# Four-layer block on one core: the scan's C values from a transfer and 16 transposes, two PSUM banks exchanged in local attention

## The chip, the cores and the metric

The kernel runs on one core of a Trainium2 chip. The metric is device time in microseconds of one launch, lower being better. The engines are named as in the profile: PE is TensorE (PEld its weight loads), DVE is VectorE, ACT is ScalarE, POOL is GpSimd, SP is SyncE, which here only issues transfers. Each engine runs its own list of instructions in order and meets the others through semaphores only.

## What is computed

Sixteen sequences of 256 tokens with 128 channels go through four layers, each wrapped as `x = x + layernorm(layer(layernorm(x)))`: multi-head attention, a two-layer local-attention block with gated feed-forward, a state-space scan, and a gated feed-forward. Two places matter here.

```
# local attention, per layer: project, normalise q and k, rotate, attend in windows, add
qkv = h @ wqkv;  q, k = l2norm(q) * qs, l2norm(k) * ksc;  q, k = rotary_xpos(q, k)
x = x + local_attention(q, k, v) @ wo
...
# scan: xb is [B, 256, 256], 16 states per channel
x_dbl = xb @ W_x
dt_low, Bm, Cm = jnp.split(x_dbl, [DT_RANK, DT_RANK + D_STATE], axis=-1)
dt = softplus(dt_low @ W_dt + b_dt)
h = h * exp(A * dt_t[..., None]) + (x_t * dt_t)[..., None] * B_t[:, None, :]
y = einsum('bdn,bn->bd', h, C_t)
```

## The kernel before

The program is a chain of stages with a barrier between them: load and statistics, attention, twice local attention with its feed-forward, the projections in front of the scan, the scan, the last feed-forward. Within a stage each engine's order is written out by hand by a `step` function whose calls are shifted against each other, so that several tiles are in flight.

**Local attention** (`window_attention`, called once per layer) works on 32 tiles T of 128 tokens. PSUM has eight banks of 512 columns. Bank QBANK = 5 takes the projection to q, bank QBANK + 1 = 6 that to k. The first 128 columns of bank 6, called YBANK, also take the transposed stream of a later tile (`turn_stream`, L961). The first 128 columns of bank 5 also take the output product of an earlier tile (`out_project`, L1033). Around the change the engines do this, for the step of tile T:

- DVE in its second half step: `norm` of tile T+2 (L889, twice 512 columns, q from bank 5 and then k from bank 6, each raising `qk_ready`), `cosines` of q (L896), `shift` of tile T+3 (L875, L876, which copy the transposed stream out of YBANK and raise `hT_ready`), `residual` of tile T-2 (L932, which reads the output product and raises `y_ready`), and then the rest of its list: evacuation (L925), statistics (L938), `invert` (L919), and `move` of the next scores (L913).
- PE in its second half step: rotated queries or keys turned (L984), `turn_stream` of tile T+3, `out_project` of tile T-2, and then, as the next tile begins, `scores` (L997), which waits for the keys that ACT copies (L827), and `project_qk` and `project_v` (L965).
- `turn_stream` waits until both normalisations of tile T+2 have left their banks. `out_project` has that same wait. `project_qk` waits for `shift` of its own tile and for an earlier `residual`, before both of its products.

**The scan** (second half of `state_space`) works on 16 sequences i, and for each on 8 pairs k of states. POOL makes the inputs (L1500) from broadcast rows of B in the DRAM tensor `m_bc_rows`, ACT the decays (L1544), DVE runs the recurrence (L1592) and, for the odd k, multiplies with broadcast rows of C (L1598). For the even k PE turns the states (L1646), ACT weighs them with a per-partition value of C from the tile CT, `m_c_turned` (L1558, into WT, `m_weighed`), and PE turns them back (L1656). CT holds, for every sequence, both 128-token halves and all 16 states, the value of C by token: 128 x 512. PE computes it at the start of the stage as 64 products of 16 columns, 128 recorded instructions (L1631), and ACT copies it out of PSUM (L1552) ahead of its first weighing. PE's first turning (L1646) waits for that copy. SP issues the broadcast transfers, two of B rows (L1477) for one of C rows (L1482), in the order of use; a row buffer's second transfer waits until its first was consumed. POOL may run four inputs ahead.

`m_bc_rows` was written by the stage before, in an order of states by which row n of B or C lies at n * 256 for B and at 16 * 256 + n * 256 for C.

## Time and profile before

| what | us |
|---|---|
| median of 3 runs | 1996.74 |
| lowest and highest | 1989.34, 1997.27 |
| the profiled execution | 2007.9 |
| its span, first to last instruction | 2006.1 |
| busy: PE, DVE | 1625.5 (81%), 1572.5 (78%) |
| busy: ACT, POOL | 1441.7 (72%), 1165.9 (58%) |

Local attention of layer 0 takes about 503 to 845 us of the span, that of layer 1 about 960 to 1290, the scan 1462 to 1890. A row of the timeline merges neighbouring instructions of one line and gives start, length from the first start to the last end, and in brackets the idle time before and what ended it. The granted clock of TensorE is a share of 2.4 GHz: 1.00 is that, 0.50 is 1.2 GHz.

### The profile page before, as it was taken

To read this page: it belongs to the slowest core of one execution; us is meant where nothing else is said; L and a number is where in the kernel's file an instruction comes from. 1 tells how busy PE (TensorE), PEld (TensorE's weight loads), DVE (VectorE), ACT (ScalarE), POOL (GpSimd) and SP (SyncE) were. 2 spreads that over 40 slices of the span, in tenths; PEclk is the share of its full clock that TensorE was granted. 3 is DMA by queue.
4 is the path that set the end of the run, shared out by engine and by line. 5 is a ranking of instruction groups with operands and counts; after the bars stand their busy time and mean duration, and the time that the engine had idled before them with its cause. 6 is when DMAs were issued, how large, how long until landed. Compare 5 with 4: busy or idle time off the path is not lost. (4 is left out here: it accounts for less than half of the span.)

```text
span 2006.1 us, 45171 instructions
## 1 busy us (share of the span) xinstructions
PE 1625.5 (81%) x12300; PEld 1223.1 (61%) x12300; DVE 1572.5 (78%) x4356; ACT 1441.7 (72%) x4477; POOL 1165.9 (58%) x1700
## 2 busy tenths in 40 slices
PE   2888888894699999997899999894986777777576
PEld 2666666663366666675566666683675565565465
DVE  4887777777699999744899999466739999999744
ACT  2997788887477777643777777546858888888645
POOL 1665555565577777542677777521038888888501
PEclk9998898997799999988899999897969989989888
DMA  5100000000000000000000000000034444444001
GB/s 163 26 2 2 1 2 2 1 1 2 1 2 0 0 0 0 1 1 0 1 1 0 0 0 0 1 1 2 8 105 129 126 126 126 125 125 126 22 12 42
DMA packets 47319, 64.54 MB, mean 32 GB/s; under 512 B 8916, under 2 KB 21184, under 8 KB 47040
## 3 DMA queue, kind: packets, MB, share of 16 engines
q1 hardware_dynamic: 47168, 62.93, 11.2%
q14 instruction: 106, 0.87, 0.1%
q8 instruction: 45, 0.74, 0.1%
HBM read 60.29 MB, written 2.62 MB: 31 GB/s over the span
## 5 line engine op out<-in xcount | busy, mean ns | idle before, releaser
L785 POOL TENSOR_SCALAR w_probs<-w_probs,w_sum 128x192 f32<-128x192 f32 (+1 forms) x512 | 253.1, 515 | 183.5 <-DVE w_sum L919 182.3
L467 POOL TENSOR_SCALAR a_probs<-a_probs,a_sum 128x256 f32<-128x256 f32 x512 | 243.4, 497 | 175.3 <-DVE a_sum L569 175.2
L1500 POOL TENSOR_TENSOR Y<-m_b_rows,m_du 128x1024 f32<-128x1024 f32 x128 | 300.8, 2365 | 68.8 <-PE ps L1666 36.5
L836 ACT ACTIVATE w_probs<-w_scores,w_min 128x192 f32<-128x192 f32 (+1 forms) x512 | 212.1, 417 | 105.7 <-DVE w_min L913 104.8
L508 ACT ACTIVATE a_probs<-a_scores,a_min 128x256 f32<-128x256 f32 x512 | 253.7, 501 | 23.0 <-DVE a_min L563 22.9
L1544 ACT ACTIVATE ps<-m_dt,m_A 128x255 f32 (+1 forms) x512 | 217.4, 471 | 30.3 <-DVE Y L1592 30.0
L563 DVE CUSTOM_DVE_ANT_0 a_scores<-ps,a_dist 128x256 f32<-128x256 f32 x512 | 186.4, 420 | 62.2 <-PE ps L647 36.4
L775 POOL TENSOR_TENSOR w_rs<-w_qk,w_xpos 128x256 f32<-128x256 f32 x256 | 207.4, 840 | 33.0 <-DVE w_qk L889 30.4
L965 PE MATMUL ps<-w_qkv,w_hT 128*128 128x512 f32 x384 | 196.0, 647 | 3.9 <-DVE w_hT L876 3.9
L1666 PE MATMUL ps<-Y,ident 128*128 128x256 f32 x512 | 136.4, 413 | 55.1 <-DVE Y L1598 55.1
L1592 DVE TENSOR_TENSOR_SCAN Y<-ps,Y 128x1024 f32<-128x1024 f32 x64 | 145.8, 2279 | 19.9 <-ACT ps L1544 19.7
L658 PE MATMUL ps<-ident,a_probs 128*128 128x128 f32 x1024 | 151.1, 287 | 11.6 <-POOL a_probs L467 5.3
L1592 DVE TENSOR_TENSOR_SCAN ps<-ps,Y 128x1024 f32<-128x1024 f32 x64 | 145.9, 2279 | 2.6 <-ACT ps L1544 2.4
L1666 PEld LDWEIGHTS ps<-Y,ident 128*128 128x128 f32 x512 | 98.5, 203 | 78.1 <-DVE Y L1598 42.0
L913 DVE CUSTOM_DVE_ANT_0 w_scores<-ps,w_mask 128x192 f32<-128x192 f32 (+1 forms) x512 | 135.1, 320 | 14.1 <-issue 5.4
L658 PEld LDWEIGHTS ps<-ident,a_probs 128*128 128x128 f32 x1024 | 120.0, 147 | 29.7 <-POOL a_probs L467 8.8
L1558 ACT ACTIVATE m_weighed<-ps,m_c_turned 128x256 f32<-128x256 f32 x256 | 106.7, 467 | 31.5 <-issue 20.4
L965 PEld LDWEIGHTS ps<-w_qkv,w_hT 128*128 128x128 f32 x384 | 71.7, 201 | 81.2 <-issue 72.6
L997 PE MATMUL ps<-w_kT,w_qT 64*128 64x192 f32 (+1 forms) x1024 | 106.3, 326 | 12.5 <-ACT w_kT L827 11.1
L1646 PE MATMUL ps<-ident,Y 128*128 128x128 f32 x512 | 86.2, 293 | 35.0 <-ACT m_weighed L1558 18.8
L1022 PE MATMUL ps<-w_probsT,w_v 128*64 128x128 f32 x1536 | 112.1, 281 | 2.4 <-DVE w_probsT L925 2.4
L1008 PEld LDWEIGHTS ps<-ident,w_probs 128*128 128x128 f32 x768 | 89.5, 141 | 36.0 <-issue 29.7
(204 smaller groups left out, 4168.7 us busy)
## 6 DMA issues: line engine op xcount, KB each, us to landing
m_b_rows<-m_bc_rows SPq DMA_DIRECT2D x128, 256.0 KB, 4.3
m_c_rows<-m_bc_rows SPq DMA_DIRECT2D x64, 256.0 KB, 3.2
X<-in_x SPq DMA_DIRECT2D x4, 512.0 KB, 6.7
out_x<-X SPq DMA_DIRECT2D x8, 256.0 KB, 2.6
w_qkv<-in_wqkv SPq DMA_DIRECT2D x2, 768.0 KB, 4.5
a_copies_in<-in_copies SPq DMA_DIRECT2D x1, 1024.0 KB, 6.2
g_w<-in_w SPq DMA_DIRECT2D x2, 341.0 KB
a_rope<-in_rope SPq DMA_DIRECT2D x1, 512.0 KB, 3.9
```

Source lines behind the costliest of these rows:

```text
L467: e.tensor_scalar(pr, pr, SM[:, u, 4 * q + j:4 * q + j + 1], 1.0, ALU.mult, ALU.mult).then_inc(S["n_ready"], 1)
L508: e.activation(PR[:, q % 4, j, :], SBS[:, q % 2, j, :], ACT.Exp, scale=-1.0, bias=MN[:, u, 4 * q + j:4 * q + j + 1], accum_out=SM[:, u, 4 ...
L563: e.tensor_tensor_reduce(SBS[:, q % 2, j, :], ps[:, SBANK + j % 2, j // 2 * SEQ:(j // 2 + 1) * SEQ], dist[:, quads[q][1], :], 2.0 ** (-8.0 ...
L658: ins = e.transpose(ps[:, TBANK + half, at:at + P], PR[:, q % 4, j, kb * P:(kb + 1) * P], ident[:, :])
L775: e.tensor_tensor(dst[:, :, x, :], src[:, :, 1 - x, :], tab[:, x, :].unsqueeze(1).to_broadcast([P, FH, FD // 2]), ALU.mult)\
L785: e.tensor_scalar(pr, pr, SM[:, m, s, j:j + 1], 1.0, ALU.mult, ALU.mult).then_inc(S["n_ready"], 1)
L836: e.activation(PR[:, t, s, j, to:to + n], SBS[:, s, j, 0:n], ACT.Exp, scale=-1.0, bias=MN[:, m, s, j:j + 1], accum_out=SM[:, m, s, j:j + 1 ...
L965: return e.matmul(ps[:, QBANK + n, :], hT[:, m // 2, at:at + P], wqkv[:, n * INNER:(n + 1) * INNER], start=True, stop=True)
L1500: e.tensor_tensor(HB[:, k % NH, :, :, :], BB[:, k, :, :].unsqueeze(2).to_broadcast([P, PN, CH, SEQ]), DU[:, m, :, :].unsqueeze(1).to_broad ...
L1544: e.activation(decay(k)[:, at + 1:at + SEQ], DT[:, ch, bass.ds(i, 1), 1:SEQ].rearrange("p a s -> p (a s)"), ACT.Exp, scale=A[:, ch, n:n + ...
L1592: e.tensor_tensor_scan(h, decay(k), hb, 0.0, ALU.mult, ALU.add).then_inc(R["h_ready"], 1)
L1666: ins = e.matmul(ps[:, ABANK, ch * SEQ:(ch + 1) * SEQ], ident[:, :], HB[:, k % NH, n, ch, :], start=(k == VECTOR[0] and n == 0 and ch == 0 ...
```

## The change

In local attention the transposed stream moves from bank 6 to bank 5 (YBANK = 5), and the output product from bank 5 to bank 6 (a new name ZBANK = 6). With that, `turn_stream` waits for the q normalisation of the previous tile only, and `project_qk` waits for the earlier `residual` before its k product only. No instruction is added or taken away.

In the scan the 64 products are gone. SP issues two transfers first, each of 128 KB: the C rows of eight sequences from `m_bc_rows` to 16 partitions of WT, which is not in use yet. PE waits for both and turns the 32 x 2048 block in 16 transposes into the same PSUM bank, in the layout that CT had.

```
--- before.py
+++ after.py
@@ -717,7 +717,7 @@
                 KEYS = [P, 192]
 
 
-                SBANK, TBANK, OBANK, QBANK, YBANK, VBANK = 0, 2, 4, 5, 6, 7
+                SBANK, TBANK, OBANK, QBANK, YBANK, ZBANK, VBANK = 0, 2, 4, 5, 5, 6, 7
 
 
 
@@ -929,7 +929,7 @@
                             if s == 1:
                                 e.wait_ge(S["o_psum"], T + 1)
                                 r = bass.ds(T, 1)
-                                e.tensor_tensor(flat(Y[:, r, :]), ps[:, QBANK, 0:P], flat(Y[:, r, :]), ALU.add).then_inc(S["y_ready"], 1)
+                                e.tensor_tensor(flat(Y[:, r, :]), ps[:, ZBANK, 0:P], flat(Y[:, r, :]), ALU.add).then_inc(S["y_ready"], 1)
 
                         def half_stats(T, m, s):
                             if s == 1:
@@ -957,7 +957,7 @@
 
                         def turn_stream(T, m):
                             e.wait_ge(S["yg_ready"], T + 1)
-                            past(e, S["qk_ready"], 2 * T)
+                            past(e, S["qk_ready"], 2 * T - 1)
                             e.transpose(ps[:, YBANK, 0:P], yg[:, m % 2, :], ident[:, :]).then_inc(S["yT_psum"], 1)
 
                         def project(T, m, n):
@@ -966,8 +966,9 @@
 
                         def project_qk(T, m):
                             e.wait_ge(S["hT_ready"], 2 * T + 2)
-                            past(e, S["y_ready"], T - 4)
                             for n in range(2):
+                                if n == 1:
+                                    past(e, S["y_ready"], T - 4)
                                 project(T, m, n).then_inc(S["qk_psum"], 1)
 
                         def project_v(T, m):
@@ -1030,7 +1031,7 @@
                                 if not isinstance(T, int) or T + 5 <= NT:
                                     e.wait_ge(S["qk_ready"], 2 * (T + 5))
                                 for c4 in range(NC):
-                                    ins = e.matmul(ps[:, QBANK, 0:P], OT[:, m % 2, c4, :], wo[:, c4, :], start=(c4 == 0), stop=(c4 == NC - 1))
+                                    ins = e.matmul(ps[:, ZBANK, 0:P], OT[:, m % 2, c4, :], wo[:, c4, :], start=(c4 == 0), stop=(c4 == NC - 1))
                                 ins.then_inc(S["o_psum"], 1)
 
                         def step(pair, prep):
@@ -1419,6 +1420,7 @@
                 names2 = ("a_ready zeroed abs exp ln dt_ready du_ready da_ready dbx_ready h_ready hc_vector hc_used "
                           "ct_psum ct_ready t_psum wt_ready wt_used skip_ready g_ready o_psum z_ready stat").split()
                 R = {n: sem("s_" + n) for n in names2}
+                rows_in = sem("s_rows_in")
                 b_in = [sem(f"s_b_in_{k}") for k in range(NPC)]
                 c_in = [sem(f"s_c_in_{v}") for v in range(NV)]
 
@@ -1470,6 +1472,10 @@
                 with nc.Block() as block:
                     @block.sync
                     def _(e):
+                        for x in range(2):
+                            e.dma_start(WT[x * NST:(x + 1) * NST, :, :, :].rearrange("n a t s -> n (a t s)").rearrange("n (b s) -> n b s", s=SEQ),
+                                        bc_rows[x * (BATCH // 2):(x + 1) * (BATCH // 2), NST * SEQ:].rearrange("b (n s) -> n b s", s=SEQ))\
+                             .then_inc(rows_in, 16)
                         for i in range(BATCH):
                             for k in range(NPC):
                                 past(e, R["dbx_ready"], (i - 1) * NPC + k + 1)
@@ -1481,6 +1487,7 @@
                                     past(e, R["hc_vector"], (i - 1) * NV + v + 1)
                                     e.dma_start(CB[:, v, :, :].rearrange("p n s -> p (n s)"),
                                                 bc_rows[i:i + 1, NST * SEQ + at:NST * SEQ + at + PN * SEQ].to_broadcast([P, PN * SEQ])).then_inc(c_in[v], 16)
+                        e.wait_ge(rows_in, 32)
                         for semaphore in b_in + c_in:
                             e.wait_ge(semaphore, 16 * BATCH)
 
@@ -1624,12 +1631,12 @@
 
                     @block.tensor
                     def _(e):
-                        for i in range(BATCH):
-                            for t in range(TPB):
-                                at = (i * TPB + t) * NST
-                                for ch in range(CH):
-                                    ins = e.matmul(ps[:, TBANK, at:at + NST], U[:, ch, i, t * P:(t + 1) * P], Wx[:, ch, DTR + NST:], start=(ch == 0),
-                                                   stop=(ch == CH - 1))
+
+                        e.wait_ge(rows_in, 32)
+                        rows_c = WT[0:2 * NST, :, :, :].rearrange("n a t s -> n (a t s)")
+                        out = ps[:, TBANK, :].rearrange("p (x b n) -> p b x n", x=2, n=NST)
+                        for b in range(BATCH // 2 * TPB):
+                            ins = e.transpose(out[:, b, :, :], rows_c[:, b * P:(b + 1) * P], ident[0:2 * NST, 0:2 * NST])
                         ins.then_inc(R["ct_psum"], 1)
 
                         def turn(s):
```

PE in the loop of local attention, from the turned keys' end over the tile boundary. The names in brackets are those under which the semaphores' hardware numbers were first used: `a_low_ready` is `qk_ready`, `x_linked` `yg_ready`, `a_stat_done` `y_ready`, `x_rstd` `hT_ready`, `a_z_psum` `oT_ready` here. Before:

```order
L147 REGISTER_ALU [waits x_linked]
L961 MATMUL ps<-ident,w_yg 128x128 [waits a_low_ready]
L1033 MATMUL ps<-w_wo,w_oT 128x128 [waits a_low_ready,a_stat_done,a_z_psum]
L1033 MATMUL ps<-w_wo,w_oT 128x128 x3
L147 REGISTER_ALU [waits a_s_psum]
L997 MATMUL ps<-w_kT,w_qT 128x128 [waits a_p_ready]
L997 MATMUL ps<-w_kT,w_qT 128x128 x3
L968 REGISTER_ALU
L965 MATMUL ps<-w_qkv,w_hT 128x512 [waits a_stat_done,x_rstd]
L965 MATMUL ps<-w_qkv,w_hT 128x512
```

and now:

```order
L147 ISA [waits x_linked]
L961 MATMUL ps<-ident,w_yg 128x128 [waits a_low_ready]
L1034 MATMUL ps<-w_wo,w_oT 128x128 [waits a_low_ready,a_stat_done,a_z_psum]
L1034 MATMUL ps<-w_wo,w_oT 128x128 x3
L147 REGISTER_ALU [waits a_s_psum]
L998 MATMUL ps<-w_kT,w_qT 128x128 [waits a_p_ready]
L998 MATMUL ps<-w_kT,w_qT 128x128 x3
L968 REGISTER_ALU
L965 MATMUL ps<-w_qkv,w_hT 128x512 [waits x_rstd]
L965 MATMUL ps<-w_qkv,w_hT 128x512 [waits a_stat_done]
```

The instructions and their order are the same; the wait for `y_ready` went from the first to the second L965, and the lower count for which L961 waits does not show in a row.

PE at the start of the scan, before:

```order
L1625 UNCONDITIONAL_BRANCH [waits barrier_Pool_Activation_PE_DVE_SP_release]
L1631 MATMUL ps<-m_wx,m_u 128x16 x64
L1646 MATMUL ps<-ident,Y 128x128 [waits a_n_ready,a_stat_done]
L1646 MATMUL ps<-ident,Y 128x128 x3
L1646 MATMUL ps<-ident,Y 128x128 [waits n0_normed_1]
L1646 MATMUL ps<-ident,Y 128x128 x3
```

and now:

```order
L1632 UNCONDITIONAL_BRANCH [waits barrier_Pool_Activation_PE_DVE_SP_release]
L1639 MATMUL ps<-ident,m_weighed 128x2x16 [waits n0_added_0]
L1639 MATMUL ps<-ident,m_weighed 128x2x16 x15
L1653 MATMUL ps<-ident,Y 128x128 [waits a_n_ready,a_stat_done]
L1653 MATMUL ps<-ident,Y 128x128 x3
L1653 MATMUL ps<-ident,Y 128x128 [waits n0_normed_1]
L1653 MATMUL ps<-ident,Y 128x128 x3
```

64 products became 16 transposes that wait for the transfers; the first turning follows as it did.

SP at the start of the scan, before:

```order
L1267 UNCONDITIONAL_BRANCH
L1471 UNCONDITIONAL_BRANCH
L1477 DMA m_b_rows<-m_bc_rows 128x512 x2
L1482 DMA m_c_rows<-m_bc_rows 128x512
L1477 DMA m_b_rows<-m_bc_rows 128x512 x2
```

and now:

```order
L1268 UNCONDITIONAL_BRANCH
L1473 UNCONDITIONAL_BRANCH
L1476 DMA m_weighed<-m_bc_rows 16x8x256 x2
L1483 DMA m_b_rows<-m_bc_rows 128x512 x2
L1488 DMA m_c_rows<-m_bc_rows 128x512
L1483 DMA m_b_rows<-m_bc_rows 128x512 x2
```

Two transfers into `m_weighed` stand ahead of all broadcast rows.

## Rows read from the trace of the kernel before

**Rows 1.** Busy time by stretch: us, then each engine's busy us, clock, DMA share, GB/s.

```profile
560.00:850.00 290.00, 275.66 (x2193) 194.74 (x2193) 262.82 (x876) 224.69 (x795) 201.77 (x340) 1.00 0.00 1
...
1600.00:1900.00 300.00, 214.14 (x1223) 169.05 (x1221) 280.44 (x208) 244.72 (x602) 245.19 (x144) 0.94 0.39 111
```

**Rows 2.** Timeline of the scan's start: start, us, engine, line, [idle before <- what ended it].

```profile
1462.62 27.46 PE L1631 MATMUL ps<-m_wx,m_u 128*128 128x16 f32 x128 [1.27 <-PEq L1267]
...
1467.15 1.41 POOL L1493 TENSOR_TENSOR m_du<-m_dt,m_u 128x256 f32<-128x256 f32 x2 [84.92 <-DVE m_dt L1583]
...
1468.65 9.73 POOL L1500 TENSOR_TENSOR Y<-m_b_rows,m_du 128x1024 f32<-128x1024 f32 x4
...
1490.12 0.60 ACT L1552 ACTIVATE m_c_turned<-ps 128x512 f32<-128x512 f32 x1 [15.37 <-PE ps L1631]
...
1493.71 2.29 DVE L1592 TENSOR_TENSOR_SCAN Y<-ps,Y 128x1024 f32<-128x1024 f32 x1 [16.28 <-ACT ps L1544]
...
1494.16 2.35 POOL L1500 TENSOR_TENSOR Y<-m_b_rows,m_du 128x1024 f32<-128x1024 f32 x1 [15.78 <-PE ps L1646]
```

**Rows 3.** Stretches of 4 us around the scan's start, same columns as rows 1.

```profile
1459.00:1463.00 4.00, 1.85 (x6) 1.11 (x7) 0.07 (x1) 2.09 (x5) 0.00 (x0) 0.69 0.03 8
1463.00:1467.00 4.00, 4.00 (x20) 4.00 (x20) 0.62 (x1) 3.21 (x6) 0.00 (x0) 0.50 0.67 120
...
1495.00:1499.00 4.00, 4.00 (x18) 3.25 (x16) 3.29 (x2) 3.94 (x9) 2.93 (x2) 0.61 0.00 0
```

**Rows 4.** DMA issues of the whole span: tiles, count, KB each, median us to landing.

```profile
m_b_rows<-m_bc_rows SPq DMA_DIRECT2D x128, 256.0 KB, 4.3
...
m_bc_rows<-m_dl SPq DMA_DIRECT2D x16, 32.0 KB, 1.5
```

**Rows 5.** One microsecond of the first broadcast transfers, same columns as rows 1.

```profile
1465.00:1466.00 1.00, 1.00 (x6) 1.00 (x7) 0.00 (x0) 0.94 (x3) 0.00 (x0) 0.50 1.06 162
```

**Rows 6.** Who ended the waits of DVE at the residual (L932), whole span: us, times.

```profile
  PE ps L1033: 32.8, 62
```

**Rows 7.** Timeline of two neighbouring tiles in the steady local attention of layer 0.

```profile
706.12 0.33 PE L961 MATMUL ps<-ident,w_yg 128*128 128x128 f32 x1 [0.44 <-DVE w_qk L889]
...
706.28 1.06 PE L1033 MATMUL ps<-w_wo,w_oT 128*128 128x128 f32 x8
...
706.88 0.59 ACT L827 ACTIVATE w_kT<-ps 128x512 f32<-128x512 f32 x1
...
707.50 0.29 DVE L932 TENSOR_TENSOR Y<-ps,Y 128x128 f32 x1 [0.16 <-PE ps L1033]
...
707.60 0.71 PE L997 MATMUL ps<-w_kT,w_qT 64*128 64x128 f32 x8 [0.25 <-ACT w_kT L827]
...
708.49 0.29 DVE L913 CUSTOM_DVE_ANT_0 w_scores<-ps,w_mask 128x128 f32<-128x128 f32 x1
...
716.36 1.06 PE L1033 MATMUL ps<-w_wo,w_oT 128*128 128x128 f32 x8
...
717.57 0.29 DVE L932 TENSOR_TENSOR Y<-ps,Y 128x128 f32 x1 [0.40 <-PE ps L1033]
```

**Rows 8.** Timeline of the pipeline's fill in layer 0, second tile.

```profile
516.49 0.90 DVE L896 TENSOR_TENSOR w_rc<-w_qk,w_xpos 128x512 f32<-128x512 f32 x1
...
516.72 0.45 PE L961 MATMUL ps<-ident,w_yg 128*128 128x128 f32 x1 [4.06 <-DVE w_qk L889]
...
517.32 0.27 DVE L875 COPY w_hT<-ps 64x128 f32<-64x128 f32 x1
```

**Rows 9.** Timeline of DVE in the scan: the skip step (L1605), once per sequence.

```profile
1615.68 0.84 DVE L1605 SCALAR_TENSOR_TENSOR m_gt<-m_u,m_D,ps 128x256 f32<-128x256 f32 x2
...
1642.34 0.87 DVE L1605 SCALAR_TENSOR_TENSOR m_gt<-m_u,m_D,ps 128x256 f32<-128x256 f32 x2 [0.52 <-PE ps L1656]
...
1667.62 0.85 DVE L1605 SCALAR_TENSOR_TENSOR m_gt<-m_u,m_D,ps 128x256 f32<-128x256 f32 x2
...
1692.03 0.84 DVE L1605 SCALAR_TENSOR_TENSOR m_gt<-m_u,m_D,ps 128x256 f32<-128x256 f32 x2
```

More of the change, by code:

```diff
@@ L717, in window_attention @@
                 KEYS = [P, 192]
-                SBANK, TBANK, OBANK, QBANK, YBANK, VBANK = 0, 2, 4, 5, 6, 7
+                SBANK, TBANK, OBANK, QBANK, YBANK, ZBANK, VBANK = 0, 2, 4, 5, 5, 6, 7
                 def chunk(s, j):
@@ L931, in residual @@
                                 r = bass.ds(T, 1)
-                                e.tensor_tensor(flat(Y[:, r, :]), ps[:, QBANK, 0:P], flat(Y[:, r, :]), ALU.add).then_inc(S["y_ready"], 1)
+                                e.tensor_tensor(flat(Y[:, r, :]), ps[:, ZBANK, 0:P], flat(Y[:, r, :]), ALU.add).then_inc(S["y_ready"], 1)
                         def half_stats(T, m, s):
@@ L959, in turn_stream @@
                             e.wait_ge(S["yg_ready"], T + 1)
-                            past(e, S["qk_ready"], 2 * T)
+                            past(e, S["qk_ready"], 2 * T - 1)
                             e.transpose(ps[:, YBANK, 0:P], yg[:, m % 2, :], ident[:, :]).then_inc(S["yT_psum"], 1)
@@ L968, in project_qk @@
                             e.wait_ge(S["hT_ready"], 2 * T + 2)
-                            past(e, S["y_ready"], T - 4)
                             for n in range(2):
+                                if n == 1:
+                                    past(e, S["y_ready"], T - 4)
                                 project(T, m, n).then_inc(S["qk_psum"], 1)
@@ L1032, in out_project @@
                                 for c4 in range(NC):
-                                    ins = e.matmul(ps[:, QBANK, 0:P], OT[:, m % 2, c4, :], wo[:, c4, :], start=(c4 == 0), stop=(c4 == NC - 1))
+                                    ins = e.matmul(ps[:, ZBANK, 0:P], OT[:, m % 2, c4, :], wo[:, c4, :], start=(c4 == 0), stop=(c4 == NC - 1))
                                 ins.then_inc(S["o_psum"], 1)
@@ L1421, in state_space @@
                 R = {n: sem("s_" + n) for n in names2}
+                rows_in = sem("s_rows_in")
                 b_in = [sem(f"s_b_in_{k}") for k in range(NPC)]
@@ L1472, in _ @@
                     def _(e):
+                        for x in range(2):
+                            e.dma_start(WT[x * NST:(x + 1) * NST, :, :, :].rearrange("n a t s -> n (a t s)").rearrange("n (b s) -> n b s", s=SEQ),
+                                        bc_rows[x * (BATCH // 2):(x + 1) * (BATCH // 2), NST * SEQ:].rearrange("b (n s) -> n b s", s=SEQ))\
+                             .then_inc(rows_in, 16)
                         for i in range(BATCH):
@@ L1483, in _ @@
                                                 bc_rows[i:i + 1, NST * SEQ + at:NST * SEQ + at + PN * SEQ].to_broadcast([P, PN * SEQ])).then_inc(c_in[v], 16)
+                        e.wait_ge(rows_in, 32)
                         for semaphore in b_in + c_in:
@@ L1626, in _ @@
                     def _(e):
-                        for i in range(BATCH):
-                            for t in range(TPB):
-                                at = (i * TPB + t) * NST
-                                for ch in range(CH):
-                                    ins = e.matmul(ps[:, TBANK, at:at + NST], U[:, ch, i, t * P:(t + 1) * P], Wx[:, ch, DTR + NST:], start=(ch == 0),
-                                                   stop=(ch == CH - 1))
+                        e.wait_ge(rows_in, 32)
+                        rows_c = WT[0:2 * NST, :, :, :].rearrange("n a t s -> n (a t s)")
+                        out = ps[:, TBANK, :].rearrange("p (x b n) -> p b x n", x=2, n=NST)
+                        for b in range(BATCH // 2 * TPB):
+                            ins = e.transpose(out[:, b, :, :], rows_c[:, b * P:(b + 1) * P], ident[0:2 * NST, 0:2 * NST])
                         ins.then_inc(R["ct_psum"], 1)
```

## The prediction

> **What bounds the kernel now.** I read the busy time by stretch first, to see which engine has no room in each stage that the change touches. In the steady local attention PE is busy for 275.7 of 290 us and DVE for 262.8; in the scan DVE is busy for 280.4 of 300 us and PE for 214.1 [rows 1]. So a gain in local attention has to shorten PE's list or a wait on PE's path, and a gain in the steady scan would have to come from DVE, which the change leaves alone there. Then I read the timeline at the places where the edits stand, and looked for who waits and who comes last.
>
> At the start of the scan one thing stands out. PE computes the C tile from 1462.62 on, for 27.46 us. ACT has nothing to do from 1474.75 to 1490.12 (15.37 us) and is released by that product; DVE is idle for 16.28 us before its scan at 1493.71, and POOL for 15.78 before its input at 1494.16 [rows 2]. All three engines that drive the scan stand still together, behind one piece of PE work. That is time on the path of the program.
>
> **The scan's edit: what goes.** With the 64 products gone, what ACT needs at 1474.75 is the two transfers, 16 transposes and its own copy.
>
> The transfers: 128 KB each, first in SP's list, so they start at about 1462.6, where the stage begins. No row shows this pattern (16 partitions, 1 KB pieces). Lower bound: the 32 KB transfers of the stage before, also in 1 KB pieces, land in 1.5 us. Upper bound: eight of these one after the other, for the 256 KB of both, 8 x 1.5 = 12.0 us. The 256 KB of a broadcast land in 4.3 us [rows 4]. I take 4.3 plus 0.4 for the second issue, since it is the same amount of data from the same tensor at the same moment: landed at 1467.3.
>
> The transposes: the 128 recorded instructions of 16 columns took 27.46 us, 0.21 us each [rows 2]. 16 of them at that pace are 3.4 us. So the tile is in PSUM at 1467.3 + 3.4 = 1470.7, and ACT comes for it at 1474.75: a margin of 4.0 us, which hides transfers and transposes. At the lower bound the margin is 7 us, at the upper one (1474.6 + 3.4 = 1478.0) the tile is 3.3 us late.
>
> What is late next: with ACT's wait of 15.37 gone, DVE keeps 16.28 - 15.37 = 0.9 us of its idle time and POOL 0.4, so neither takes over as the bound. The whole 15.4 us come off.
>
> **The scan's edit: what is added.** Two issues stand ahead of every broadcast row in SP's list. Moved past them are the B rows, for which POOL waits, and the C rows, for which DVE waits. The first B row lands at about 1462.6 + 4.3 = 1466.9, but POOL starts only at 1468.65, when its own m_du (from 1467.15, 1.41 us) is ready [rows 2, 4]: 1.75 us of cover. Two issues cost about 0.9 us, and 256 KB at the 162 GB/s that the first transfers reach [rows 5] 1.6 us, partly the same time. That is 1.6 to 2.5 us against 1.75: 0 to 0.8 us. I take 0, as the issue of the second overlaps the first one's bytes. At the upper bound of the transfers the first B row would land at 1462.6 + 12.0 + 4.3 = 1478.9, 10.3 us after POOL wants it; that is the end of the range here.
>
> The clock: the granted level falls to 0.50 (1.2 GHz) as PE drains the stage before, stays at 0.50 through the products although PE was busy all the time, and begins to rise between 1495 and 1499, with the scan's own work [rows 3]. So the removed work did not buy a faster clock, and its absence costs none by these rows. The Trainium skill, TensorE: Matmul & The Clock Gate, Part 1, says that sustained activity is what releases the throttle. By that rule alone, 27 us without a pause would have brought the high level, and taking them away would lose it; this trace does not agree, as the 0.50 throughout shows.
>
> The few partitions: the Trainium skill, SBUF — State Buffer, section on the DMA port swizzle, says that partitions 0 to 15 reach only 4 of 16 ports and gives 104 GB/s for them. By its figure, as an estimate, the 256 KB would take 2.5 us on the wire, longer than spread over all ports, and no run here shows it yet; the sum would stay as it is.
>
> **Local attention.** DVE waits 32.8 us in 62 places at the residual for the output product [rows 6], which looks like the prize. Reading neighbouring tiles shows two kinds. In the odd kind PE stands 0.44 us before the transposed stream at 706.12, until DVE's second normalisation is out; then the output product runs from 706.28 to 707.34, and the residual starts at 707.50 after a wait of 0.16. In the even kind PE comes late by its own work: the output product starts at 716.36 with nothing waited for, and the residual waits 0.40 [rows 7]. The new wait for q alone changes nothing in the even kind. In the odd kind the transpose slips into PE's idle time, and the output product, which still waits for both normalisations, starts at 706.12 instead of 706.28. DVE gains 0.16 us. But its next meeting with PE is the scores, and these start at 707.60 because ACT's keys (706.88 + 0.59) end then; DVE reads them from 708.49 on, right behind their end at 708.31. So the 0.16 becomes idle time there. PE itself gains nothing, as it waits for the same keys. Price: 0. Best case, if DVE were the bound after all: 16 odd tiles in each of 2 layers x 0.16 = 5.1 us.
>
> In the fill the transpose at 516.72 waited 4.06 us, and would start one normalisation earlier. Yet DVE reads it only at 517.32, behind its cosines (516.49 + 0.90) [rows 8]. Those cover the transpose before and after: 0. The wait of the k product for the residual is one that PE never meets, as the residual is over at 707.79 and the projections follow the scores that end at 708.31 [rows 7]: 0. A loss here would need an added instruction, and none is added.
>
> **Sum.** 2007.9 (the profiled execution) - 15.4 - 0 = 1992.5. That execution lies 11.2 us above the median of the three runs, 1996.74; the gap at the scan's start is fixed work, so I take the same 15.4 off the median: 1981.3.
>
> **Rivals.**
> 1. Local attention gives its 5.1 us too: 1976.2. For it speaks that DVE is 91% busy there; against it that the wait reappears at the scores. Chance 0.12.
> 2. The row transfers are slow and hold up the broadcast rows: 15.4 - 10.3 = 5.1 us gained, 1991.6. The many 1 KB pieces speak for it; the 1.5 us for 32 of them, latency included, against it. Chance 0.10.
> 3. The C tile was not what ACT waited for, and another release stands close behind: no change, 1996.7. The three idle times of 15.4 to 16.3 us that end in one chain speak against it. Chance 0.04.
> 4. Slower: PE now stands idle ahead of the scan and the scan runs its sequences at the lower clock. A sequence takes 24.41 us undisturbed (1667.62 to 1692.03) and 26.66 with a stretch of lower clock in it (1615.68 to 1642.34) [rows 9]: 2.25 us each. The gain is used up from 15.4 / 2.25 = 7 more such sequences; all 16 would give 1981.3 + 36 = 2017. Against it speaks that the clock came back within a few us of the scan's first turnings after having been low for 30 us. Chance 0.04.
>
> The forecast itself gets 0.70. The disturbed sequences come and go, and the three runs before spread over 7.9 us.
>
> **Range and chances.** The range reaches from below rival 1, 1973, to rival 2, 1991. A measurement of this kernel can tell 0.5% from no change, 10 us. The forecast's 15.4 us are more than that by 5, so I count 0.05 of its 0.70 as within 0.5%. Faster: 0.65 + 0.12 = 0.77. Same: 0.05 + 0.10 + 0.04 = 0.19. Slower: 0.04.
>
> **What would show it.** In the profile after: the two transfers land before 1468; 16 transposes end before ACT's copy of the tile, which starts right behind a decay (no wait on PE); POOL's first input starts within 1 us of where it did, after m_du; DVE's idle time before its third scan is about 1 us instead of 16.28. In local attention, PE's wait before the transposed stream in the odd tiles moves to the output product, the residual's wait goes there and stays 0.4 in the even ones, and two tiles still take the same time. I am wrong if ACT still waits several us before its copy, if POOL waits for B rows, if two tiles of local attention get shorter, or if the clock of the scan stays at 0.50 beyond its first sequence.

## The result, and the profile after

The changed kernel takes 1990.93 us (median of 20 executions, 1985.25 to 1994.92), the kernel before 1995.97 us measured beside it (20 executions, 1989.34 to 2005.24). The ratio is 0.9974, with a 95% interval of 0.9962 to 0.9986: 5.0 us faster, where 15.4 were forecast. The interval does not reach 1, but the gain is below the 0.5% that the prediction took as the least that a measurement can tell.

The two profiled executions differ by more: 1994.92 us with a span of 1993.1, against 2007.9 and 2006.1. The 13.0 us between the spans, cut at the first instruction of each stage and, in the scan, at DVE's skip steps:

| Stretch, us | before | after | difference |
|---|---|---|---|
| ahead of local attention, layer 0 (code untouched) | 503.3 | 500.5 | -2.8 |
| local attention of layer 0 | 350.2 | 353.0 | +2.8 |
| FFN of layer 0 | 79.0 | 80.1 | +1.1 |
| local attention of layer 1 | 352.0 | 353.6 | +1.6 |
| FFN of layer 1 and the scan's products | 178.2 | 176.1 | -2.1 |
| scan, from the clearing of its PSUM bank to the first skip | 54.5 | 39.1 | -15.4 |
| scan, first skip to last | 371.3 | 374.0 | +2.7 |
| the rest | 117.6 | 116.7 | -0.9 |

The scan's start gives what was forecast, to the tenth. Nearly everything else moves as well, in stages that the edit does not touch too. That is what the experiments have to explain.

**The scan's start.** Timeline of the changed kernel (start, us, engine, line, tiles, and the idle time before it); the rows answer to [rows 2]:

```profile
1463.26 0.80 SPq L1476 DMA_DIRECT2D m_weighed<-m_bc_rows  x2
...
1467.21 1.91 PE L1639 MATMUL ps<-ident,m_weighed 32*128 32x32 f32 x16 [5.18 <-DMA m_weighed<-m_bc_rows]
...
1467.83 1.41 POOL L1500 TENSOR_TENSOR m_du<-m_dt,m_u 128x256 f32<-128x256 f32 x2 [84.57 <-DVE m_dt L1590]
...
1469.32 9.70 POOL L1507 TENSOR_TENSOR Y<-m_b_rows,m_du 128x1024 f32<-128x1024 f32 x4
...
1475.35 0.57 ACT L1559 ACTIVATE m_c_turned<-ps 128x512 f32<-128x512 f32 x1
...
1475.98 1.11 PE L1653 MATMUL ps<-ident,Y 128*128 128x128 f32 x4 [6.86 <-ACT m_c_turned L1559]
...
1478.91 2.29 DVE L1599 TENSOR_TENSOR_SCAN Y<-ps,Y 128x1024 f32<-128x1024 f32 x1 [0.84 <-ACT ps L1551]
...
1479.36 2.35 POOL L1507 TENSOR_TENSOR Y<-m_b_rows,m_du 128x1024 f32<-128x1024 f32 x1 [0.34 <-PE ps L1653]
```

The copy of the C tile at 1475.35 has no wait left. PE is now the one that stands idle, for 5.18 us until the rows land and for 6.86 us until the copy is made. DVE's idle time before its third scan is 0.84 us instead of 16.28, POOL's 0.34 instead of 15.78, and POOL's first product starts right behind m_du, so the B rows did not come late. The transfers, in the row of DMA issues (count, KB each, median us to landing), which answers to [rows 4]:

```profile
m_weighed<-m_bc_rows SPq DMA_DIRECT2D x2, 128.0 KB, 3.3
```

And the clock, in stretches of 4 us (length, busy us of PE, PEld, DVE, ACT, POOL, then granted clock, DMA share, GB/s), beside [rows 3]:

```profile
1462.00:1466.00 4.00, 0.03 (x1) 0.00 (x0) 0.07 (x1) 3.47 (x7) 0.00 (x0) 0.84 0.42 82
1466.00:1470.00 4.00, 1.91 (x16) 1.78 (x16) 0.83 (x2) 3.06 (x6) 2.09 (x3) 0.50 1.02 161
1470.00:1474.00 4.00, 0.00 (x0) 0.00 (x0) 4.00 (x2) 2.98 (x8) 4.00 (x2) 0.50 0.99 299
...
1478.00:1482.00 4.00, 3.90 (x12) 3.34 (x13) 2.54 (x3) 3.47 (x10) 3.38 (x2) 0.53 0.80 268
1482.00:1486.00 4.00, 2.40 (x20) 2.06 (x19) 3.35 (x3) 3.87 (x10) 2.37 (x2) 1.00 0.08 29
```

The level of 0.50 (1.2 GHz) ends about 19 us after the stage began, where it lasted more than 30 us before. The C tile took 1.91 us of PE in it instead of 27.46; the rest of PE's work there is the scan's first turnings.

**Local attention.** The steady part of layer 0 and of the scan, same columns, beside [rows 1], and the wait that answers to [rows 6] (us, times, longest):

```profile
560.00:850.00 290.00, 276.97 (x2193) 195.84 (x2193) 262.96 (x876) 224.80 (x795) 201.68 (x340) 1.00 0.00 1
1600.00:1900.00 300.00, 203.76 (x1168) 160.44 (x1168) 279.90 (x242) 241.39 (x594) 239.03 (x141) 0.93 0.39 106
```

```profile
DVE Y L932 <- PE ps L1034: 28.6, 36, 3.6
```

The wait for the output product goes from 62 places to 36 and gives 4.2 us, and PE and DVE are as busy in the 290 us as they were. The timeline of the two tiles of [rows 7] shows why nothing comes of it:

```profile
705.59 0.33 PE L961 MATMUL ps<-ident,w_yg 128*128 128x128 f32 x1
...
706.28 1.13 PE L1034 MATMUL ps<-w_wo,w_oT 128*128 128x128 f32 x8 [0.36 <-DVE w_qk L889]
...
706.95 0.59 ACT L827 ACTIVATE w_kT<-ps 128x512 f32<-128x512 f32 x1
...
707.56 0.29 DVE L932 TENSOR_TENSOR Y<-ps,Y 128x128 f32 x1
707.67 0.71 PE L998 MATMUL ps<-w_kT,w_qT 64*128 64x128 f32 x8 [0.27 <-ACT w_kT L827]
...
717.65 0.29 DVE L932 TENSOR_TENSOR Y<-ps,Y 128x128 f32 x1 [0.40 <-PE ps L1034]
```

In the odd tile the transpose slips in ahead of the wait, the output product waits for the second normalisation in its stead, and the scores wait for ACT's keys. The even tile keeps its 0.40. Two tiles take 20.06 us, as before.

### The profile page after: what moved, and what is told of

It reads as the page before. It is cut to its first block and busy times, and to the rows that moved or that the text cites. A ratio compares the mean times of both kernels' runs of the same rounds, so it can differ in the third digit from the quotient of the medians.

```text
span 1993.1 us, 44907 instructions
## 1 busy us (share of the span) xinstructions
PE 1605.1 (81%) x12188; PEld 1201.1 (60%) x12188; DVE 1572.7 (79%) x4356; ACT 1441.4 (72%) x4477; POOL 1163.8 (58%) x1700
## 5 line engine op out<-in xcount | busy, mean ns | idle before, releaser
L965 PE MATMUL ps<-w_qkv,w_hT 128*128 128x512 f32 x384 | 199.9, 658 | 5.1 <-DVE w_hT L876 5.1
L913 DVE CUSTOM_DVE_ANT_0 w_scores<-ps,w_mask 128x192 f32<-128x192 f32 (+1 forms) x512 | 135.0, 319 | 15.5 <-issue 5.7
L965 PEld LDWEIGHTS ps<-w_qkv,w_hT 128*128 128x128 f32 x384 | 72.5, 203 | 83.7 <-issue 74.1
```

The costliest lines, as they stand in the source:

```text
L965: return e.matmul(ps[:, QBANK + n, :], hT[:, m // 2, at:at + P], wqkv[:, n * INNER:(n + 1) * INNER], start=True, stop=True)
```

## The experiments

**The theory**: the scan's edit gives its 15.4 us in every execution, and the local edit or the clock takes some of it. **The rivals**: the scan's gain is given back later in the scan; or nothing is taken, and the first measurement caught the kernel before in short executions. They ran on four chips; the kernels of one group ran on one chip and share its executions of the kernel before, whose median stands with the group. A ratio compares all executions of the two kernels and is not exactly that of the two medians.

**One part at a time** (before: 2002.11 us). The scan's edit alone leaves these lines of the change out; the local edit alone consists of them. Beside them ran the kernel before and the changed kernel, unaltered.

```diff
-                SBANK, TBANK, OBANK, QBANK, YBANK, VBANK = 0, 2, 4, 5, 6, 7
+                SBANK, TBANK, OBANK, QBANK, YBANK, ZBANK, VBANK = 0, 2, 4, 5, 5, 6, 7
...
-                            past(e, S["qk_ready"], 2 * T)
+                            past(e, S["qk_ready"], 2 * T - 1)
...
-                            past(e, S["y_ready"], T - 4)
                             for n in range(2):
+                                if n == 1:
+                                    past(e, S["y_ready"], T - 4)
```

> The scan's edit alone; local attention as before. Theory A (local attention costs time): the trace of after shows the scan's start 15.5 us shorter, and the two local-attention stages 2.8 and 1.6 us longer than before (503.3 to 853.5 against 500.5 to 853.5, and 932.5 to 1284.5 against 933.6 to 1287.2), so without that edit the time is 10 to 15 us below before, ratio 0.993 to 0.995. Theory B (the clock): the scan's earlier start changes where the stretches of 1.2 GHz fall, and they give back most of the 15.4 us in a typical execution; then this kernel is as fast as after, ratio 0.997 to 0.998.

Measured: 1987.56 us, ratio 0.9936 (0.9913 to 0.9958).

> The local-attention edit alone; the scan computes its C tile as before. Theory A: slower than before by 5 to 10 us, ratio 1.003 to 1.005. Theory B: no difference, ratio within 0.001 of 1. In both the steady pair of tiles takes 20.06 us as before, and the output product waits 0.4 us for DVE where the transposed stream did.

Measured: 2005.4 us, ratio 1.0025 (1.0001 to 1.0048).

> The kernel before, unchanged, for a second trace of it. Its profiled execution was 2007.9 us, 11 above its median. Theory B: a typical trace has a shorter scan than that one (449.4 us from its first instruction to the next stage's), by fewer sequences of the scan with stretches at 1.2 GHz. Theory A: the scan is as long, and the local-attention stages are shorter than 350 and 352 us.

Measured: 2003.27 us, ratio 1.0008 (0.9988 to 1.0028).

> The changed kernel, unchanged, for a second trace of it. Theory A: local-attention stages again 353 us and 353.6 us. Theory B: these lengths vary with the clock in the pipeline's fill, and come out near 350 in some executions; the scan lies between 434 and 440 us.

Measured: 1988.07 us, ratio 0.9932 (0.9908 to 0.9956).

What follows: the same changed kernel that was 0.26% faster in the first measurement is 0.68% faster here, and the intervals do not meet. The scan's edit takes 15.7 us off before (2003.27 to 1987.56) and 17.3 us off the local edit (2005.4 to 1988.07). So its 15.4 us do arrive. In the traces its first skip comes 39.1 us after the stage's start instead of 54.5, and the whole scan to the last skip falls from 422.0 to 407.8 us.

The local edit gives nothing and may cost something. Its trace, beside that of the kernel before, has a longer layer 0. First and last start of the clearing that begins each local attention (L761) and each FFN (L1091, before L1090); first the local edit alone:

```profile
L761 POOL MEMSET w_probs<- x2: 3511/3511/3511, 499.5 to 932.6; 128x4096 f32 x2
```

```profile
L1091 POOL MEMSET g_hg<- x2: 1377/1377/1377, 852.5 to 1284.3; 114x1536 f32 x2
```

and then the kernel before, run beside it:

```profile
L761 POOL MEMSET w_probs<- x2: 3511/3511/3511, 502.0 to 931.2; 128x4096 f32 x2
```

```profile
L1090 POOL MEMSET g_hg<- x2: 1377/1377/1377, 852.2 to 1283.3; 114x1536 f32 x2
```

Layer 0 takes 353.0 us with the edit and 350.2 without, although two steady tiles take 20.06 us in both. The difference is in the fill. Stretches of 4 us, 8 and 40 to 48 us after the stage began, columns as above, with the local edit alone:

```profile
507.50:511.50 4.00, 0.99 (x2) 0.00 (x0) 1.78 (x3) 1.53 (x5) 0.00 (x0) 0.93 0.00 0
539.50:543.50 4.00, 2.11 (x17) 1.49 (x13) 3.78 (x13) 2.93 (x12) 3.57 (x6) 0.83 0.02 6
543.50:547.50 4.00, 4.00 (x7) 1.80 (x6) 3.01 (x10) 2.18 (x10) 3.72 (x6) 0.50 0.00 0
```

and at the same distance in the kernel before:

```profile
510.00:514.00 4.00, 1.41 (x2) 0.00 (x0) 1.39 (x2) 1.56 (x5) 0.00 (x0) 0.50 0.00 0
542.00:546.00 4.00, 2.11 (x22) 1.38 (x19) 3.94 (x15) 3.17 (x12) 3.57 (x7) 1.00 0.03 6
546.00:550.00 4.00, 4.00 (x22) 2.28 (x22) 3.71 (x14) 2.98 (x11) 4.00 (x6) 1.00 0.00 0
```

In the first of these traces the clock rises early and falls to 0.50 (1.2 GHz) again by 543.5, where PE is busy for the whole 4 us with 7 matmuls recorded in it against 22. The work behind it comes later by that.

This path is not the edit's own. A later run, the kernel before with products of zeros added in the scan (e6_fill_before), has local attention unchanged, and its layer 0 takes 353.1 us. The stretches at the same distances from its start at 495.8:

```profile
503.80:507.80 4.00, 0.94 (x2) 0.00 (x0) 1.83 (x3) 1.49 (x5) 0.00 (x0) 0.93 0.00 0
535.80:539.80 4.00, 2.12 (x16) 1.49 (x13) 3.72 (x13) 2.87 (x12) 3.58 (x7) 0.82 0.02 6
539.80:543.80 4.00, 4.00 (x7) 1.85 (x6) 3.01 (x10) 2.23 (x10) 3.68 (x5) 0.50 0.00 0
```

They are nearly the rows of the local edit alone. So the moved waits are not needed for the longer layer 0.

**The banks without the waits, and a filler against the fall of the clock** (before: 1999.3 us). The first of these exchanges the two PSUM banks and keeps both old waits and the old scan. The next two put four products of a tile of zeros, which add nothing to the sum, ahead of PE's wait in three of four state groups of each sequence, with the old and with the new start of the scan; the fourth is the changed kernel once more.

```diff
+                            if k != VECTOR[0]:
+                                for n in range(4):
+                                    e.matmul(ps[:, ABANK, 0:SEQ], ident[:, :], ZR[:, :], start=False, stop=False)
```

> The two banks exchanged in local attention, with the waits as before; scan as before. In three traces with the local-attention edit TensorE's clock rises once at 8 to 12 us of the layer-0 stage and falls to 0.50 at 43 to 47 us, and the stage takes 353.0 us; in the three traces without it neither happens, and it takes 350.2. Theory C (the bank of the stream, that is what stands in the PSUM banks, moves the clock): 353.0 us and both marks are there. Theory D (the earlier waits do it, by moving PE's work): 350.2 us and no marks.

Measured: 1996.76 us, ratio 1.0000 (0.9973 to 1.0027).

> The kernel before with filler work for PE in the scan: 4 products of 256 zero columns, added into the open output bank, ahead of the wait for DVE's product at pairs 3, 5 and 7, where PE stands idle. Theory B (stretches of 1.2 GHz in the steady scan make the time scatter and hide part of the gain): the sequences all take 24.4 us instead of 24.4 to 26.7, the time is 3 to 6 us below before, and the spread of the executions gets smaller. If the filler gets in the way instead: sequences of 25 us and more, 8 us slower or worse.

Measured: 2024.6 us (2023.75 to 2027.76), ratio 1.0128.

> The scan's edit alone, with the same filler. Theory B: 15.4 us below the kernel with filler and the old start of the scan, and less scatter; against before 18 to 21 us faster, ratio about 0.990. If the scan's edit itself is worth less than 15 us, for a reason other than the clock: about 5 to 10 us between the two filler kernels.

Measured: 2011.68 us (2005.15 to 2020.95), ratio 1.0062.

> The changed kernel again, to place its ratio: the first measurement gave 0.9974 (0.9962 to 0.9986), the second, e4_after_again, 0.9932 (0.9908 to 0.9956). Theory: the sum of a scan's start 15.4 us shorter and local-attention stages 3 to 5 us longer, 10.5 to 12.5 us below before, ratio 0.9940 to 0.9948. If the first number was the right one, 0.997.

Measured: 1991.73 us, ratio 0.9958 (0.9938 to 0.9979). This interval meets that of the first measurement as well as those of the others.

The filler failed as a way to hold the clock without cost: 3 to 6 us less were expected of it, and it cost 25.3. Its group of the trace from 1480 to 1900 us (times, busy us and mean ns, idle time before it) shows 89.5 us of added PE work, and sequences went from 24.4 to 25.6 us and more:

```profile
L1669 PE MATMUL ps<-m_zeros,ident 128*128 128x256 f32 x378 | 89.5, 379 | 0.0
```

As a comparison it still served. With that much more on PE's path the scan's edit took 12.9 us off (2024.6 to 2011.68), and the first skip came 15.5 us earlier (54.6 to 39.1). The start's gain does not depend on the steady scan. The exchange of banks shows no cost by itself. Its trace met neither expectation: the clock rose early in layer 0 and did not fall at 40 to 48 us, and the stage took 349.9 us.

**Does the local edit cost?** (before: 2004.72 us.) The two halves and the whole again, and the scan's edit with the exchanged banks and the old waits.

> The scan's edit alone, beside the full change, the local edit alone and a mixed version, all on one chip. Theory A (the scan's edit gives 14 to 16 us, the local edit costs some us through the clock): 13 to 16 us under before, ratio 0.9925 to 0.9935, and 2 to 5 us under the full change. Rival B (the local edit costs nothing, and what the earlier runs showed beside it is scatter of the clock): within 1.5 us of the full change. Trace: first skip 39.1 us after the scan's decays begin, first-layer local stage 350.2 us.

Measured: 1983.56 us, ratio 0.9900 (0.9869 to 0.9931).

> The full change, beside the scan's edit alone. Theory A: 9 to 12 us under before (ratio 0.994 to 0.9955), first-layer local stage 353.0 us in the trace. Rival B: the same time as the scan's edit alone.

Measured: 1989.1 us, ratio 0.9927 (0.9901 to 0.9954).

> The scan's edit, with the two PSUM banks exchanged in local attention but both old waits kept. What it is to tell: whether the bank exchange or the moved waits bring the longer first-layer local stage. If the moved waits do (theory A in its narrow form): time of the scan's edit alone, stage 350 us, no fall of the clock 43 to 48 us into the stage. If the exchange does: time of the full change, stage 353 us. Rival B: all three the same.

Measured: 1982.63 us, ratio 0.9912 (0.9877 to 0.9947).

> The local edit alone, a second time on another set. Theory A: 2 to 5 us over before (ratio 1.001 to 1.0025), first-layer local stage 353.0 us. Rival B: ratio 1.000 within 0.001. The prediction's price for this edit was 0, its best case 5.1 us faster (ratio 0.9974).

Measured: 2005.19 us, ratio 1.0006 (0.9983 to 1.0030).

The medians speak for a cost of 5.5 us beside the scan's edit and of 0.5 us without it. The traces broke the simple rule: the scan's edit alone had 352.8 us in layer 0 this time, and the full change 350.1. So the length is not tied to the edit.

**Which of the two waits?** (before: 2005.4 us.) All with the scan's edit and the exchanged banks: with both old waits, with only the transposed stream's wait moved, with only that of the k product moved, with both (the changed kernel).

```diff
-                            past(e, S["qk_ready"], 2 * T)
+                            past(e, S["qk_ready"], 2 * T - 1)
```

```diff
-                            past(e, S["y_ready"], T - 4)
                             for n in range(2):
+                                if n == 1:
+                                    past(e, S["y_ready"], T - 4)
```

> The scan's edit and the exchanged banks, both old waits kept, a second time. Theory A (the moved waits cost the local edit's time, the banks do not): 15 to 22 us under before, 2 to 6 us under the full change; the four stages from the first local one to the scan sum to about 955.4 us in the trace. Rival B (scatter of the clock): within 1.5 us of the full change, with a sum of 958 us or more.

Measured: 1990.71 us, ratio 0.9928 (0.9905 to 0.9950).

> As before it, and the transposed stream waits for q alone; the q and k products keep the old wait for the residual. Theory A1 (the earlier transpose brings the clock's early rise and its later fall): first-layer local stage 353.0 us, the four stages' sum 962.8, the time of the full change. Theory A2 (the later wait does it): sum 955.4, the time of the banks alone.

Measured: 1989.16 us, ratio 0.9932 (0.9908 to 0.9956).

> The banks exchanged, the transposed stream waits for q and k as before, and the wait for the residual stands ahead of the k product alone. Theory A2: sum of the four stages 962.8 us and the time of the full change. Theory A1: sum about 955.4 and the time of the banks alone; PE never meets this wait in the trace of the full change, which speaks for A1.

Measured: 1988.78 us, ratio 0.9930 (0.9903 to 0.9957).

> The full change, beside these. Theory A: sum of the four stages 962.8 us, 2 to 6 us above the exchanged banks with the old waits. Rival B: the same time as that.

Measured: 1989.59 us, ratio 0.9933 (0.9912 to 0.9954).

The times do not tell the four apart, and the 2 to 6 us expected between the old waits and the full change did not show. The sums of the traces still seem to part by the edit. The sum of the four stretches from the first local attention to the scan's start, one execution each:

| Kernels | sums, us |
|---|---|
| with both waits moved (7) | 958.7, 962.8, 962.8, 962.8, 962.9, 963.0, 963.1 |
| with one of them (2) | stream 958.6, k product 955.9 |
| banks exchanged, old waits (3) | 955.3, 955.4, 959.4 |
| without the local edit (6) | 955.4, 957.8, 958.8, 959.3, 959.4, 959.4 |

Six of seven with both waits moved lie at 962.8 or above, none of the other eleven does. Neither wait alone shows it, in one trace of each. The values stand in steps and not in a spread, which fits a clock that falls once more or once less in a fill.

But the groups are not alike ahead of the edited code. In ten of the eighteen traces the clock comes back about 8.5 us after layer 0 began, in the other eight after about 18 us or more. Its last fall ahead of the stage lies 22.14 to 22.30 us before the stage's start in all of the ten, and 22.33 to 23.07 in seven of the eight (20.49 in the last): hundredths of a microsecond, set in code that no kernel here changes, go with one path or the other. Six of the seven with both waits moved are among the ten, and four of the other eleven.

With the early return, layer 0 takes 353.0 to 353.1 us with both waits moved (6) and in the unchanged code (1), and 349.9 with the banks exchanged and the transposed stream's wait as before (3); with the return at 18 us it takes 350.1 to 350.3 in seven, whatever the waits. So a good part of what looks like the edit in this table is which path an execution happened to take. What is left is the sum at the early return, 962.8 or more against 958.8 for the one trace of the unchanged code, and one trace does not settle it.

The scan, in the same traces, from the stage's start to the last skip, without the fillers: 422.0 to 425.8 us in five traces of the old start (median 422.7), and 405.9 to 413.1 in eleven of the new one (median 407.8). The medians are 14.9 us apart. What the long ones have in common shows in the skip step's starts in two executions of the changed kernel, first the profiled one of the result:

```profile
1526.83 0.85 DVE L1612 SCALAR_TENSOR_TENSOR m_gt<-m_u,m_D,ps 128x256 f32<-128x256 f32 x2
1552.05 0.85 DVE L1612 SCALAR_TENSOR_TENSOR m_gt<-m_u,m_D,ps 128x256 f32<-128x256 f32 x2
1578.66 0.87 DVE L1612 SCALAR_TENSOR_TENSOR m_gt<-m_u,m_D,ps 128x256 f32<-128x256 f32 x2 [0.52 <-PE ps L1663]
1605.57 0.87 DVE L1612 SCALAR_TENSOR_TENSOR m_gt<-m_u,m_D,ps 128x256 f32<-128x256 f32 x2 [0.43 <-PE ps L1663]
```

and then the first repetition of the same kernel:

```profile
1523.71 0.85 DVE L1612 SCALAR_TENSOR_TENSOR m_gt<-m_u,m_D,ps 128x256 f32<-128x256 f32 x2
1548.97 0.85 DVE L1612 SCALAR_TENSOR_TENSOR m_gt<-m_u,m_D,ps 128x256 f32<-128x256 f32 x2
1573.38 0.85 DVE L1612 SCALAR_TENSOR_TENSOR m_gt<-m_u,m_D,ps 128x256 f32<-128x256 f32 x2
1597.85 0.85 DVE L1612 SCALAR_TENSOR_TENSOR m_gt<-m_u,m_D,ps 128x256 f32<-128x256 f32 x2
```

The sequences take 25.22, 26.61 and 26.91 us in the one and 25.26, 24.41 and 24.47 in the other. The windows of 12 us over the same part give the clock, in the profiled one

```profile
1576.00:1588.00 12.00, 7.96 (x46) 6.17 (x46) 11.37 (x8) 10.65 (x26) 10.22 (x6) 0.93 0.39 109
1588.00:1600.00 12.00, 9.71 (x54) 7.87 (x52) 10.03 (x7) 9.06 (x24) 8.37 (x6) 0.88 0.39 122
1600.00:1612.00 12.00, 9.94 (x40) 8.04 (x41) 11.53 (x10) 8.99 (x22) 9.71 (x7) 0.72 0.45 126
```

and in the repetition

```profile
1576.00:1588.00 12.00, 9.07 (x58) 7.28 (x58) 11.79 (x8) 10.63 (x27) 9.57 (x8) 1.00 0.54 131
1588.00:1600.00 12.00, 7.85 (x48) 5.84 (x46) 11.90 (x11) 10.17 (x27) 11.45 (x6) 1.00 0.42 131
```

One program, two clocks, 6.8 us between the scans (413.1 and 406.3). In the repetition the next 12 us, from 1600 to 1612, have 1.00 as well.

## Why the prediction was wrong

All runs beside each other, differences of medians within one chip:

| What | differences, us | mean |
|---|---|---|
| scan's edit alone or added to the local edit, 4 pairs | -15.0, -17.3, -16.1, -21.2 | -17.4 (95%: -19.6 to -15.0) |
| local edit alone or added to the scan's, 4 pairs | +2.8, +0.5, +5.5, +0.5 | +2.3 (-0.3 to +4.6) |
| full change against before, four later chips | -14.0, -7.6, -15.6, -15.8 | -13.3 (-15.3 to -11.2) |
| full change against before, first measurement | -5.0 | |

(The intervals of this table were made by drawing the executions of each kernel again, 4000 times; they hold the scatter of executions and not that between chips. The -15.0 and +2.8 use all executions of before on that chip, the repeated kernel's among them. The pair with fillers, -12.9, is not in the first row.)

- **What bounds the start of the scan: right.** ACT's wait of 15.37 us was for the C tile, DVE and POOL stood behind it, and all three are free now.
- **The transfers: right in kind, a little long.** Landed 3.3 us after issue at the median, where 4.3 + 0.4 was taken; PE could start at 1467.21, where 1467.3 was forecast, although the first issue came at 1463.26 instead of 1462.6. The 16 transposes took 1.91 us instead of 3.4. The tile's margin was 6.2 us (1469.12 to 1475.35) instead of 4.0. The estimate of 2.5 us on the wire for both, from the 104 GB/s that the Trainium skill, SBUF — State Buffer, section on the DMA port swizzle, gives for partitions 0 to 15, is not contradicted by 3.3 us to landing; no run here separates wire from latency.
- **The broadcast rows: right.** POOL's first product started at 1469.32, right behind m_du.
- **The local pair of tiles: right.** The wait moved from the transpose to the output product, 0.36 of the 0.44 us stood there, and the pair kept its length.
- **"Price: 0" for local attention: not settled.** It was priced by the steady tiles and by one tile of the fill, at a given clock. In the traces the four stretches from local attention on come to 962.8 us at the median against 959.1 without the edit, 3.7 us longer, but the two groups differ already in the clock's path ahead of it. In whole times the edit costs 2.3 us, and the interval reaches 0. The 2.8 us in layer 0 come with an early return and a later fall of the clock, which the unchanged code has too (353.1 us). No run set the clock alone, so it is not shown that the moved waits cost anything.
- **"The gap at the scan's start is fixed work, so I take the same 15.4 off the median": the step that failed.** The gap is fixed work: the first skip comes 39.1 us after the stage's start in eleven of the twelve traces with the edit (39.7 in the other), and 54.5 to 54.6 us in five of the six without it (53.3 in the other), whatever stands beside it. What failed is the step from there to the whole time, which held every other stage where it was. In the two profiled executions the four stretches after the start of local attention gave back 3.4 us and the later scan 2.7. Over the repetitions the full change is worth 7.6 to 15.8 us, 13.3 at the mean, and the first measurement gave 5.0. Known parts of what is missing are the 0.6 us of the next point and the 0 to 5 us of the local edit. That 15.4 less 2.3 is 13.1 and so near to 13.3 is partly chance, as the four pairs of the scan's edit alone have a mean of 17.4. The 8.3 us that the first measurement lacks against the later mean stay unexplained. Most of them stand in the kernel before: it was at 1995.97 there and at 1999.3 to 2005.4 on the four later chips, while the changed kernel was at 1988.1 to 1991.7 everywhere. The three executions behind the forecast's 1996.74 are not to blame, as twenty beside the change gave 1995.97.
- **"Its absence costs none" for the clock: right at the start, and a small loss behind it.** From the second skip to the third it takes 25.2 to 25.3 us in nine of the eleven traces with the new start, against 24.66 in four of the five with the old one: 0.6 us. The rival of a scan at the lower clock did not come: the high level returned within 19 us. The profiled execution has disturbed sequences (2.7 us more from first skip to last), but so has the one before, and the repetition has none above 25.3 us.
- **Rival 2 and rival 3** fell at once, by POOL's start and by ACT's copy. **Rival 1**, that local attention gives 5.1 us, is excluded by both runs of that edit alone (ratios 1.0025 and 1.0006; its 5.1 us would be 0.9974).
- **The range and the chances.** The first measurement, 1990.93, lies inside the range by 0.07 us (its upper edge is 1991, although rival 2, which it was to reach, stands at 1991.6). That is luck, and so is that rival 2's number came nearest, since what it described did not happen. Only 0.05 was kept of the forecast's 0.70 for a change that a measurement can't tell, although the profile before lay 11.2 us above its median and the text itself said that disturbed sequences come and go.

What stays open: why the kernel before ran shorter in the first measurement than in the four later ones, and whether that is the chip or the hour. The stretch ahead of local attention, whose code no kernel here touches, took 495.6 to 503.8 us in these traces, which alone is more than the first measurement's whole difference. And whether the local edit costs anything, between 0 and 5 us, is not settled.

No version is shown to be better than the changed kernel: the scan's edit with or without the exchanged banks and the old waits measured 1982.6 to 1990.7 us, the changed kernel 1988.1 to 1991.7. On one chip of two the first was 6.5 us ahead, on the other 1.1 us behind. Nothing here speaks for moving the waits.

## What to carry to other kernels

A gap in which three engines stand behind one piece of PE work is worth its full length in its stage, if what replaces the work is ready before the next engine asks for it: look for that first, and the margin (here 6.2 us) says how safely. Where the clock moves the time by as much as the edit, a gain that is certain in its stage is not yet the gain of the whole: one pair of kernels, 6 to 29 executions each, came out 5.0, 7.6, 14.0, 15.6 and 15.8 us apart in five measurements. Forecast the difference, let the scatter between measurements into the chances, and repeat on several chips before an edit under 1% is judged. And before a longer stage is laid to an edit, look whether a trace of the unchanged code takes the same path of the clock.

## What the runs showed of the hardware

- The granted clock is not a function of the program. Two executions of one kernel had 1.00 and 0.72 in the same part of the scan, and stages took one of a few lengths (349.9 to 350.3 or 352.8 to 353.1 us for local attention of layer 0, and 350.1, 350.2 and 353.1 for the same unchanged code of it), not a spread.
- 27 us of unbroken products of 16 columns stayed at 0.50 [rows 3]. In the fill of layer 0, with the local edit alone, the clock rose while PE ran four products of 512 columns from 505.09 on for 3.40 us, to 0.93 in the stretch from 507.5; in the kernel before, run beside it, the same products from 507.63 on, 3.78 us long, ended at 0.50, and the level was still 0.50 in the stretch from 510. The Trainium skill, TensorE: Matmul & The Clock Gate, Part 1, has sustained activity as what releases the throttle; the first of these agrees with it, and the scan's start in the kernel before does not.
- Transposes of 32 partitions took 0.12 us each (16 in 1.91 us) at the level of 0.50, against 0.21 us for products of 128 partitions and 16 columns at the same level (128 in 27.46 us).
- Two transfers of 128 KB to 16 partitions each landed in 3.3 us at the median. The 256 KB broadcasts of the same trace took 4.3 us for the B rows and 3.2 us for the C rows.
